# Attention and routed feed-forward layer: order of ScalarE in stage A, output projection in bf16 parts, shared output bias added with the routed ones

### What is the reference?

```python
q, k, v = split(x @ W_qkv.T); q = softmax(q) * HEAD_DIM ** -0.5; k = exp(k)
# per head, buckets of 64: cumulative sums of k and of k^T v over the earlier buckets
attn = (q @ context) / max(q . cumsum_k, 1e-6)
x = layernorm(x + attn @ W_out.T)
logits = x @ router_w.T + router_b          # top 2 of 8, weights w1 + w2 = 1
ffn_e(x) = gelu(x @ w1_e.T + b1_e) @ w2_e.T + b2_e
x = layernorm(x + ffn_shared(x) + sum over the top 2 of w_e * ffn_e(x))
```

### What does the change do?

ScalarE's step has the exponential of the keys and the copy of the values directly behind the exponential of the queries, ahead of the two layer norm activations. The output weights and the transposed attention are held as high and low bf16 parts, and the projection is three products of them; ScalarE writes the high part of the attention, VectorE subtracts to get the low part, GpSimd splits the weights in step 0. The shared output bias is no longer added to each residual tile: GpSimd adds it once to the 8 routed biases (the two weights of a token sum to 1), and the table goes through memory. x2 has four buffers and is stored itself.

```diff
 # SyncE
+            sp.dma_start(wout_f, wout_d).then_inc(s_wf, 16)
-            sp.dma_start(wout[:, :, 0:D], wout_d).then_inc(s_w0, 16)
+            sp.dma_start(b2t[:], b2_d[0:EXPERTS]).then_inc(ld_b2s, 16)
...
-                    wait(sp, s_x2b, t - 3)
-                    sp.dma_start(one(res_v, t - 4), x2b[k % 2]).then_inc(st_res[k % 2], 16)
+                    wait(sp, s_x2, t - 3)
+                    sp.dma_start(one(res_v, t - 4), x2[k % 4]).then_inc(st_res[k % 4], 16)
...
+                if isinstance(t, int) and t == 2:
+                    sp.wait_ge(s_b2t, 1)
+                    sp.dma_start(b2_sum_d, b2t[:]).then_inc(st_b2, 16)
...
-                sp.dma_start(b2[b], b2_d[bass.ds(e, 1), :].rearrange("a n -> (a n)").partition_broadcast(P))\
+                sp.dma_start(b2[b], b2_sum_d[bass.ds(e, 1), :].rearrange("a n -> (a n)").partition_broadcast(P))\
 # TensorE
                 if live(t, 2):
                     wait(pe, s_attn, t - 1)
                     wait(pe, s_aTe, t - 2)
+                    wait(pe, s_aTl, t - 2)
...
-                    for g in range(KC):
-                        mm = pe.matmul(WO[:, 0:RW], attnT[k % 2][:, g * P:(g + 1) * P], wout[:, g, :],
-                                       start=(g == 0), stop=(g == KC - 1))
+                    for m, (ap, wp) in enumerate(((0, 0), (0, 1), (1, 0))):
+                        if ap:
+                            wait(pe, s_aTl, t - 1)
+                        for g in range(KC):
+                            mm = pe.matmul(WO[:, 0:RW], attnT[ap][k % 2][:, g * P:(g + 1) * P], wout[wp][:, g, :],
+                                           start=(m == 0 and g == 0), stop=(m == 2 and g == KC - 1))
 # ScalarE
-                    act.activation(attnT[k % 2], ATT[:, 0:D], ACT.Copy).then_inc(s_aTe, 1)
+                    act.activation(attnT[0][k % 2], ATT[:, 0:D], ACT.Copy).then_inc(s_aTe, 1)
...
                     act.activation(eq[k % 2], qs, ACT.Exp).then_inc(s_expq, 1)
-                if live(t, 3):
-                    o = (k + 1) % 2
-                    wait(act, s_shift, t - 2)
-                    wait(act, s_x2l, t - 4)
-                    wait(act, s_x2b, t - 4)
-                    act.activation(x2[o], s[o][:, 0:D], ACT.Identity, bias=shift[o], scale=rstd[o]).then_inc(s_x2, 1)
-                    wait(act, st_rows[o], loads(t, k, 2, -2 + k % 2))
-                    act.activation(x2s[o][:, 0:D], s[o][:, 0:D], ACT.Identity, bias=shift[o], scale=rstd[o])\
-                        .then_inc(s_x2h, 1)
                 if live(t, 0):
                     wait(act, s_kv, t + 1)
                     wait(act, s_ctx, 2 * (t - 1))
...
                     act.activation(vx[k % 2][:, :, 0:P], KV[:, D:2 * D].rearrange("p (g n) -> p g n", g=KC),
                                    ACT.Copy).then_inc(s_vc, 1)
+                if live(t, 3):
+                    o = (k + 1) % 2
+                    wait(act, s_shift, t - 2)
+                    wait(act, s_x2l, t - 6)
+                    wait(act, st_res[(k + 1) % 4], loads(t, k, 4, 0 if k % 4 == 3 else -1))
+                    act.activation(x2[(k + 1) % 4], s[o][:, 0:D], ACT.Identity, bias=shift[o], scale=rstd[o]).then_inc(s_x2, 1)
+                    wait(act, st_rows[o], loads(t, k, 2, -2 + k % 2))
+                    act.activation(x2s[o][:, 0:D], s[o][:, 0:D], ACT.Identity, bias=shift[o], scale=rstd[o])\
+                        .then_inc(s_x2h, 1)
 # VectorE, between the logits (L915) and the reciprocal's first copy (L920)
+                if live(t, 2):
+                    wait(dve, s_aTe, t - 1)
+                    wait(dve, s_wo, t - 3)
+                    dve.tensor_tensor(attnT[1][k % 2], ATT[:, 0:D], attnT[0][k % 2], ALU.subtract).then_inc(s_aTl, 1)
 # GpSimd
-                    pool.tensor_tensor(x2s[o][:, D:2 * D], x2[o], x2s[o][:, 0:D], ALU.subtract).then_inc(s_x2l, 1)
-
-                    wait(pool, st_res[o], loads(t, k, 2, -2 + k % 2))
-                    pool.tensor_tensor(x2b[o], x2[o], b2s[:], ALU.add).then_inc(s_x2b, 1)
+                    pool.tensor_tensor(x2s[o][:, D:2 * D], x2[(k + 1) % 4], x2s[o][:, 0:D], ALU.subtract).then_inc(s_x2l, 1)
+                if isinstance(t, int) and t == 0:
+                    pool.wait_ge(s_wf, 16)
+                    pool.tensor_copy(wout[0][:, :, 0:D], wout_f).then_inc(s_wsp0, 1)
+                    pool.wait_ge(s_wsp0, 1)
+                    pool.tensor_tensor(wout[1][:, :, 0:D], wout_f, wout[0][:, :, 0:D], ALU.subtract).then_inc(s_wsp, 1)
+                    pool.wait_ge(ld_b2s, 32)
+                    pool.tensor_tensor(b2t[:], b2t[:], b2s[:], ALU.add).then_inc(s_b2t, 1)
```

More of the change, by code:

```diff
@@ L61 @@
 CHUNK = ALL_W // W_CHUNKS
-REGION = 14080
+REGION = 14592
 SCRATCH = 8192
@@ L103, in build @@
         tok_d = nc.dram_tensor("token_rows_split", (N_TOK, 2 * D), HALF, kind="Internal").ap()
+        b2_sum_d = nc.dram_tensor("b2_with_shared", (EXPERTS, D), F32, kind="Internal").ap()
         slot_d = nc.dram_tensor("slot_rows_split", (SLOTS, ROW // 2), F32, kind="Internal").ap()
@@ L111, in build @@
         b1 = sb("b1", [P, (EXPERTS + 1) * FC], F32)
-        b2s = sb("b2_shared", [P, D], F32)
+        b2s = sb("b2_shared", [EXPERTS, D], F32)
+        b2t = sb("b2_table", [EXPERTS, D], F32)
         rw = sb("rw", [P, KC, EXPERTS], F32)
@@ L142, in build @@
         wqkv = [carve("A", KC * (RW + 2 * D), HALF).rearrange("p (c n) -> p c n", c=KC) for _ in range(2)]
-        wout = carve("A", KC * RW).rearrange("p (c n) -> p c n", c=KC)
+        wout = [carve("A", KC * RW, HALF).rearrange("p (c n) -> p c n", c=KC) for _ in range(2)]
         xs = [carve("A", 2 * KC * P, HALF).rearrange("p (k n) -> p k n", k=2 * KC) for _ in range(2)]
@@ L147, in build @@
         ek = [[carve("A", D) for _ in range(2)] for _ in range(2)]
-        x2 = [carve("A", D) for _ in range(2)]
+        x2 = [carve("A", D) for _ in range(4)]
         x2s = [carve("A", 2 * D, HALF) for _ in range(2)]
-        x2b = [carve("A", D) for _ in range(2)]
         r_at = at["A"]
@@ L156, in build @@
         attn = [carve("A", D) for _ in range(2)]
-        attnT = [carve("A", D) for _ in range(2)]
+        attnT = [[carve("A", D, HALF) for _ in range(2)] for _ in range(2)]
         s = [carve("A", RW) for _ in range(2)]
         wout_rows = carve("A", KC * D).rearrange("p (c n) -> p c n", c=KC)
+        wout_f = carve("A", KC * D).rearrange("p (c n) -> p c n", c=KC)
         rwc = carve("A", KC * EXPERTS).rearrange("p (c e) -> p c e", c=KC)
@@ L213, in build @@
         ld_xT, ld_xr, ld_w = sems("ld_xT", 2), sems("ld_xr", 4), sems("ld_w", 2)
-        st_res, st_rows, st_zero = sems("st_res", 2), sems("st_rows", 2), sem("st_zero")
+        s_wsp0 = sem("s_wsp0")
+        s_wf, s_wsp, s_b2t, st_b2, s_aTl = sem("s_wf"), sem("s_wsp"), sem("s_b2t"), sem("st_b2"), sem("s_aTl")
+        st_res, st_rows, st_zero = sems("st_res", 4), sems("st_rows", 2), sem("st_zero")
         s_q, s_kv, s_eqT, s_ctx = sem("s_q"), sem("s_kv"), sem("s_eqT"), sem("s_ctx")
@@ L226, in build @@
         s_aTe, s_xh, s_x2h, s_wh = sem("s_aTe"), sem("s_xh"), sem("s_x2h"), sem("s_wh")
-        s_wl, s_ve, s_rstd, s_x2l, s_xl, s_x2b = (
-            sem("s_wl"), sem("s_ve"), sem("s_rstd"), sem("s_x2l"), sem("s_xl"), sem("s_x2b"))
+        s_wl, s_ve, s_rstd, s_x2l, s_xl = (
+            sem("s_wl"), sem("s_ve"), sem("s_rstd"), sem("s_x2l"), sem("s_xl"))
         s_r, s_hot, s_rank, s_below, s_pow, s_slots, s_experts = (
@@ L352, in _ @@
             sp.dma_start(wout_rows, wout_rows_d).then_inc(s_wrows, 16)
-            sp.dma_start(b2s[:], b2_d[EXPERTS:EXPERTS + 1, :].rearrange("a n -> (a n)").partition_broadcast(P))\
+            sp.dma_start(wout_f, wout_d).then_inc(s_wf, 16)
+            sp.dma_start(b2s[:], b2_d[EXPERTS:EXPERTS + 1, :].rearrange("a n -> (a n)").partition_broadcast(EXPERTS))\
                 .then_inc(ld_b2s, 16)
-            sp.dma_start(wout[:, :, 0:D], wout_d).then_inc(s_w0, 16)
+            sp.dma_start(b2t[:], b2_d[0:EXPERTS]).then_inc(ld_b2s, 16)
             sp.dma_start(b1[:], b1_d).then_inc(s_w0, 16)
@@ L446, in _ @@
             for i in range(2):
-                sp.wait_ge(st_res[i], 16 * TILES // 2)
+                for q in range(i, 4, 2):
+                    sp.wait_ge(st_res[q], 16 * TILES // 4)
                 sp.wait_ge(st_rows[i], 16 * TILES // 2)
@@ L486, in _ @@
                     sp.wait_ge(s_experts, 1)
+                    sp.wait_ge(st_b2, 16)
                     load_b2(HEAD, 0)
@@ L633, in step @@
                     if isinstance(t, int) and t == 2:
-                        pe.wait_ge(s_w0, 32)
+                        pe.wait_ge(s_wsp, 1)
                         pe.wait_ge(s_rwo, 1)
@@ L798, in step @@
                 if isinstance(t, int) and t == TILES + 2:
+                    act.wait_ge(s_w0, 16)
                     act.wait_ge(s_res, TILES)
@@ L952, in step @@
                     dve.wait_ge(s_rwp, 1)
```

(13 more changed lines are left out.)

### What does the profiler show before the change?

The page is one execution under the profiler, slowest core; times in us unless marked ns, Lnnn a source line. Parts: engine busy times, 40 slices in busy tenths (PEclk is TensorE's granted clock), DMA queues, the critical chain, the costliest instruction groups (busy, mean ns, idle before and its releaser), DMA issues.

```text
span 760.5 us, 22041 instructions
## 1 busy us (share of the span) xinstructions
PE 730.6 (96%) x6334; PEld 603.7 (79%) x6335; DVE 371.7 (49%) x1042; ACT 458.0 (60%) x1012; POOL 413.8 (54%) x474
## 2 busy tenths in 40 slices
PE   4999999999989999999999999999999999999996
PEld 3766666666868888888888888888888887778885
DVE  4777777777773333333343333333333433333566
ACT  4788888887535555454545545455555554665675
POOL 2788889888448887144334343343333442333387
PEclk9999999999999999999999999999999999999999
DMA  7788878787559995643344434443344433544763
GB/s 251 216 266 251 279 235 267 243 270 214 154 186 273 263 262 165 102 71 51 57 67 69 60 54 58 69 69 55 58 60 69 69 48 56 60 59 68 201 161 138
DMA packets 135309, 106.97 MB, mean 141 GB/s; under 512 B 71392, under 2 KB 124640, under 8 KB 135264
## 3 DMA queue, kind: packets, MB, share of 16 engines
q1 hardware_dynamic: 121968, 88.63, 44.6%
q0 software_dynamic: 13296, 17.77, 14.4%
HBM read 50.00 MB, written 42.87 MB: 122 GB/s over the span
## 4 chain that ended last, share of the span: by engine, by line
PE 87%; DVE 3%; issue 3%; ACT 2%; POOL 2%; DMA 2%; SPq 0%; DVEq 0%; POOLq 0%; ACTq 0%
PE bank L685 31%; PE bank L704 30%; PE bank L573 7%; PE bank L564 4%; PE bank L735 4%; PE bank L721 4%; PE bank L639 3%; PE bank L628 2%; DMA region<-token_rows_split 1%; DMA rw<-in_rwT 1%; PE bank L599 1%; PE bank L605 1%; POOL region L1349 1%; DVE region L1125 1%; ACT region L824 1%
## 5 line engine op out<-in xcount | busy, mean ns | idle before, releaser
L790 ACT ACTIVATE region<-bank,b 128x256 f32<-128x256 f32 (+1 forms) x448 | 202.7, 453 | 244.3 <-PE bank L685 191.3
L685 PE MATMUL bank<-region,weights 128*128 128x256 bf16 x2256 | 254.5, 273 | 5.6 <-DMA region<-token_rows_split 3.3
L1125 DVE TENSOR_TENSOR region<-region 128x512 bf16<-128x512 f32 (+1 forms) x224 | 145.7, 650 | 227.8 <-ACT region L777 227.2
L704 PE MATMUL bank<-weights,region 128*128 (+1 forms) x2208 | 251.1, 273 | 1.2 <-DVE region L1125 0.9
L685 PEld LDWEIGHTS bank<-region,weights 128*128 (+1 forms) x2256 | 218.5, 98 | 37.0 <-issue 10.5
L704 PEld LDWEIGHTS bank<-weights,region 128*128 128x128 bf16 x2208 | 213.2, 98 | 30.1 <-DVE region L1125 2.7
L1327 POOL DMA_INDIRECT residual_rows<-region,row_slot x71 | 114.0, 1606 | 129.8 <-DVE region L1167 112.4
L777 ACT ACTIVATE region<-region 128x512 bf16<-128x512 f32 (+1 forms) x224 | 131.7, 588 | 5.5 <-PE bank L704 3.7
L1312 POOL TENSOR_SCALAR row_slot<-mark,const 128x1 int32<-128x1 f32 x71 | 26.2, 374 | 126.2 <-DMA residual_rows<-region,row_slot 83.2
L1296 POOL DMA_INDIRECT slot_rows_split<-region,slot_i x64 | 67.9, 1061 | 18.1 <-issue 14.9
L1255 POOL TENSOR_TENSOR weights<-region,weights 128x1152 f32 (+1 forms) x32 | 76.0, 2374 | 0.0
(11 more groups left out here) (139 smaller groups left out, 614.9 us busy)
## 6 DMA issues: line engine op xcount, KB each, us to landing
region<-in_ffn SPq DMA_DIRECT2D x32, 576.0 KB, 4.3
slot_rows_split<-zero SPq DMA_DIRECT2D x31, 286.5 KB, 4.3
region<-token_rows_split SPq DMA_DIRECT2D x16, 512.0 KB, 6.0
region<-residual_rows SPq DMA_DIRECT2D x27, 256.0 KB, 4.8
region<-in_b SPq DMA_DIRECT2D x40, 128.0 KB, 3.3
region<-in_xT SPq DMA_DIRECT2D x16, 256.0 KB, 4.1
region<-in_x SPq DMA_DIRECT2D x32, 128.0 KB, 4.1
token_rows_split<-region SPq DMA_DIRECT2D x32, 128.0 KB, 3.9
```

The costliest lines, as they stand in the source:

```text
L685: mm = pe.matmul(H[f % 4][:, 0:TILE], weights(part * ALL_W + c * FF + f * P, P), XT[p][:, xpart * KC + c, :], start=(m == 0 and c == 0), s ...
L704: mm = pe.matmul(Y[h][:, 0:D], src[:, f, h * P:(h + 1) * P], w2, start=(f == 0 and part == 0 and src is hh), stop=(f == FC - 1 and src is hl))
L790: act.activation(hf[f // 2 % 2][:, f % 2, columns(n)], H[f % 4][:, 0:width], ACT.Gelu_apprx_tanh, bias=bias).then_inc(s_g, 1)
L1125: dve.tensor_tensor(hl[:, 2 * g:2 * g + 2, columns(n)], hf[g % 2][:, :, columns(n)], hh[:, 2 * g:2 * g + 2, columns(n)], ALU.subtract).the ...
```

### How fast was the old version?

| what | before |
|---|---|
| time, median of 3 (lowest to highest) | 765.62 us (764.88 to 766.04) |
| profiled execution: time, span | 762.37 us, 760.5 us |
| busy over the span: PE, PEld, DVE, ACT, POOL | 96%, 79%, 49%, 60%, 54% |
| PE busy in 140 to 180 us | 39.31 of 40 us |
| ACT, POOL, DVE busy in 140 to 180 us | 32.59, 35.37, 29.15 of 40 us |
| DMA share in 140 to 180 us | 0.80 (249 GB/s) |
| granted TensorE clock | 1.00 in every stretch |

### What happened to the run time?

Run time went down by 0.95%.

| what | before | after |
|---|---|---|
| time, median | 765.83 us (764.88 to 766.55, 4 runs) | 757.98 us (756.77 to 758.91, 4 runs) |
| ratio after / before, 95% interval | | 0.9905 (0.9887 to 0.9924) |
| profiled execution: time, span | 762.37 us, 760.5 us | 757.17 us, 755.3 us |

The changed kernel is 0.95% faster, 7.9 us by the medians. The lines have moved: L573 is now L583, L564 is L574, L639 (projection) is L653, L628 is L639, L833 (value copy) is L839, L881 (mask) is L896.

The account below looks back on a forecast made before the run. TensorE was taken to set stage A's pace, a tile every 5.39 us. Projection 7, order 3 and bias addition 0.5 gave 10.5 us less, 755.1 us, rounded up to 755.5 us; range 750.5 to 761 us.

Parts of the forecast that it names:

- The projection: Stage A, TensorE: output projection as six bf16 matmuls takes 0.67 us instead of 0.89, 0.22 us less a tile, 7 us in all.
- The order: ScalarE, stage A: keys and values straight behind the queries' exponential; copy ends about 0.9 us earlier, perhaps 0.1 us a tile, 3 us.
- The sum of both: Stage A: shorter projection, 0.22 us a tile (7 us), plus ScalarE's new order, perhaps 0.1 us a tile (3 us).
- The subtraction on VectorE fits: VectorE, stage A: new subtraction of about 0.4 us should fit in the 0.59 us VectorE waits ahead of L920.
- The weights' split on GpSimd costs nothing: GpSimd, start: the split of the output weights falls into its idle start and costs nothing.
- The bias addition: GpSimd loses 0.74 us a tile; counted under 1 us, where the last tiles drain; 0.5 in the sum.
- The later stage only starts sooner: Stage after stage A: should just start sooner; no gain of its own in the sum.
- The rival: Subtraction and later transposed copies push mask or query exponential 0.5 us a tile, TensorE gains 0.3: 772 us; slower given 0.06.

### Why the prediction came true in time and only in part in its reasons

The forecast was 755.5 us (750.5 to 761); measured was 757.98 us. The forecast gain of 10 us lay between the start of tile 3 and tile 31, where 9.9 us came, less the 2.2 us by which tile 3 started later: 7.7 us, near the 7.9 us by the medians.

**Main cause.** ScalarE's new order is what made the kernel faster. With that edit alone the old kernel took 756.46 us, ratio 0.9891 (0.9859 to 0.9923), as good as the whole change with 0.9905 (0.9887 to 0.9924). With the order undone and all the rest kept it took 766.68 us, 0.3% slower than before. Keys and values copied directly behind the queries' exponential end the wait ahead of the next context matmul, 5.39 us a tile becoming 5.07 us.

**The projection, forecast at 0.22 us a tile and 7 us in all: this step failed.** The matmuls did get shorter, by 0.19 us (from the projection's start to the next context matmul's start, 0.89 us with the reordering alone and 0.70 us in the changed kernel). But the mask on VectorE now ends after the projection's last matmul has started, and the weight loads follow it by 0.05 us. So they are no longer hidden, the four context matmuls take 0.57 us instead of 0.46 us, and the interval fell by only 0.09 us beyond the reordering (5.07 to 4.98 us). Even those 28 times 0.09 = 2.5 us between tile 3 and tile 31 were given back in the profiled execution of the changed kernel: ScalarE waited 12.9 us for chunks of expert weights, against 6.9 us with the reordering alone, and the stretch took 143.13 and 142.90 us. With half of each chunk left unloaded the two took 140.13 and 142.34 us, which shows that the load traffic took it. It does not take it always: with full chunks and the weights' split a step later ScalarE waited 5.3 us and the stretch took 140.54 us. What sets the size of these waits stays open.

**The order, forecast at another 0.1 us a tile: right mechanism, mis-sized.** It was named as the wait that would absorb the shorter projection, and it does (interval 5.39 us with the order undone). Alone it measured 0.32 us a tile, 0.08 us of gap and 0.24 us because four float32 weight loads no longer start behind the wait. The forecast read only the gap and took the 0.70 us of the matmuls behind it as fixed; before the change these weight loads stood idle for 0.52 us under the projection, and that row was there to be read.

**The sum of both** was forecast at 0.32 us a tile, 10 us; tiles 3 to 31 gained 9.9 us, 0.41 us a tile in the common rhythm less the waits. Two errors of opposite sign made it right, and that is luck.

**The subtraction on VectorE fits: right.** With it and without the reordering the interval stayed at 5.39 us, and in the new rhythm the mask starts 0.04 us after the end of the context matmul that it reads (61.19 against 60.42 plus 0.73), so the subtraction does not push it.

**The weights' split on GpSimd costs nothing: wrong.** It held up four small VectorE operations, 1.88 us instead of 0.38 us, and TensorE stood 2.12 us instead of 1.23 us ahead of its first context matmul. Tile 3 started 2.2 us later than before; with the split one step later it started 0.1 us later, and the kernel took 753.55 us (ratio 0.9866, 0.9831 to 0.9901). About 0.9 us is shown to be the split's; the rest were matmuls at half speed, which also came in an execution without the split and did not come in one with it.

**The bias addition, forecast at under 1 us: nothing that can be measured.** With an addition of the same size put back on GpSimd the kernel took 756.26 us, and the drain of the pipeline behind tile 31 lasted 23.97 against 23.93 us.

**The later stage only starts sooner: right up to the wait for token rows**, which ends 7.6 us sooner (219.70 against 227.32 us). Behind it the profiled execution ran 1.67 us slower through 48 matmuls at a granted clock of 0.50 and 0.68.

**The rival**, a slip of ScalarE and VectorE by 0.5 us a tile to 772 us, did not occur; the limit that did appear, the load of the next chunk, was not among the forecast's. That load may start only when GpSimd is done with the chunk before, and took 4.5 us to land by the median while the step shrank to 4.98 us. The load that ScalarE stood 1.92 us for took 5.9 us.

The Trainium skill, "Perfetto Trace Analysis", section "Identifying the Most-Contended Engine", calls matmul busy time a poor measure of how near TensorE is to its limit. This case agrees: TensorE showed 39.31 of 40 us busy before, and the same matmuls still fitted into 0.32 us less a tile once reordered.

### What carries over to other kernels?

- An idle gap in front of matmuls can be worth more than its length (0.32 us for a gap of 0.08 us here): look also at the weight loads behind it and at how long the same matmuls take when nothing is waited for.
- Where two limits stand a tenth of a microsecond apart, price each edit alone, and after each ask what ends next: here the mask on VectorE, then the double-buffered chunk load whose time to land (4.5 us) comes near the new interval (4.98 us). Such a near tie shifts easily: the same tiles with the same loads took 143.13 us, and 140.54 us once the weights' split at the start came a step later. One trace does not give its price.
- Set-up work moved to an "idle" engine is free only if it holds up nothing on the engine beside it.

### What did the runs show of the hardware?

GpSimd's operations from 9.79 to 12.34 us stretched four 128x8 TENSOR_SCALAR of VectorE from 0.38 to 1.88 us; they ended at 12.44, 0.1 us after GpSimd's last. One by one, the first ended at 11.69 and the third at 12.37, each 0.03 us after a GpSimd operation had ended (11.66 and 12.34); the second and the fourth took 0.16 us. The Trainium skill, "SBUF — State Buffer", section "SBUF: two separate sides", describes a port pair of VectorE and GpSimd as an exclusive lock held for a whole instruction, with the loser fully blocked, where the VectorE operation is in a two-port mode or has two inputs in SBUF. These ends agree with the lock; in which mode the four ran, no trace here shows. With the GpSimd work a step later the four took 0.39 us.

TensorE's clock near the start differs between executions. With the addition back on GpSimd, the windows view (columns as above) shows the 1.2 GHz level from 17 us on, after TensorE had stood idle for 2.14 us up to 15.89:

```profile
17.00:19.00 2.00, 2.00 (x9) 0.90 (x7) 0.95 (x4) 0.67 (x3) 1.39 (x2) 0.50 0.91 297
19.00:21.00 2.00, 2.00 (x12) 0.73 (x10) 0.00 (x0) 0.76 (x3) 1.61 (x1) 0.67 0.28 109
```

In the changed kernel's own execution the four matmuls at 15.62 took 1.24 us instead of 0.70 us while the clock column shows 1.00 there, so near the start the durations are the safer reading. An idle time of the same length does not settle it: the changed kernel with half chunks stood 2.11 us ahead of the same four and they took 0.70 us.
